# Unit 0 of a selective-scan tower: a first load of four steps' rows, and dt rows on ScalarE's queue

## The edit

For unit 0 the dt parts have semaphores of their own, and ScalarE's queue writes them and loads the decay rows of half 0. SyncE writes the x and B parts, then loads the rows of the first four steps of half 0, then those of the other twelve, then the decay rows and rows of half 1. ScalarE's work for unit 1 (embT, h0) stands between the steps of unit 0's front. In the later units the order of the queues stays, and the waits are split by semaphore.

```diff
-WRITES = 3 * PARTS
+WRITES = 2 * PARTS
+FIRST_Q = 4
...
+        dts_written = [[sem(f"dts_written_{par}_{h}") for h in range(T2)] for par in ("even", "odd")]
+        first_rows = sem("first_rows")
...
# write_decay:
-                                     part[:, XB + h * D:XB + (h + 1) * D]).then_inc(rows_written[par][h], 16)
+                                     part[:, XB + h * D:XB + (h + 1) * D]).then_inc(dts_written[par][h], 16)
# load_decay:
-                    sp.wait_ge(rows_written[par][h], written_count(n))
+                    sp.wait_ge(dts_written[par][h], dts_count(n))
# load_rows:
-                def load(n, first=False):
+                def load(n, first=False, q0=0, q1=Q, loaded=rl_loaded[h]):
...
-                                x = src[par, 0:NPROD, h].rearrange("r (g b q) d -> b r g (q d)", b=NB, q=Q)[b]
-                                sp.dma_start(dst[row:row + NPROD].rearrange("r g q d -> r g (q d)"),
-                                             x[:, PH * e:PH * (e + 1)]).then_inc(rl_loaded[h], 16)
+                                x = src[par, 0:NPROD, h].rearrange("r (g b q) d -> b r g q d", b=NB, q=Q)[b]
+                                sp.dma_start(dst[row:row + NPROD, :, q0:q1].rearrange("r g q d -> r g (q d)"),
+                                             x[:, PH * e:PH * (e + 1), q0:q1].rearrange("r g q d -> r g (q d)")
+                                             ).then_inc(loaded, 16)
...
-            for name in SP_LATE:
+            for name in parts:
                 steps[name](0, first=True)
+            load_rows(0)(0, first=True, q1=FIRST_Q, loaded=first_rows)
+            load_rows(0)(0, first=True, q0=FIRST_Q)
+            load_decay(1)(0, first=True)
             load_rows(1)(0, first=True)
...
# ScalarE:
-            for n, table in ((0, LATE), (1, EARLY)):
-                for t in range(TU):
-                    run(table, n, t, first=(n == 0))
+            def write_first_dt(i, part, e, step):
+                late(act, None, 0).after(e, step)
+                for h in range(T2):
+                    act.dma_start(xs[0, NPROD + i, h],
+                                  part[:, XB + h * D:XB + (h + 1) * D]).then_inc(dts_written[0][h], 16)
+
+            for name in ACT_LATE:
+                late_steps[name](0, True)
+                if name == "ln":
+                    embT(1)
+                elif name == "hi_dt":
+                    write_first_dt(0, HI, "act", "hi_dt")
+                    h0(1)
+                elif name == "mid_dt":
+                    write_first_dt(1, MID, "act", "mid_dt")
+                    write_first_dt(2, LO, "pool", "lo_dt")
+            act.wait_ge(dts_written[0][0], dts_count(0))
+            act.wait_ge(zeroed_dve, 1)
+            for i in range(PARTS):
+                x = xs[0, NPROD + i, 0].rearrange("(g b q) d -> b q g d", b=NB, q=Q)
+                for b in range(NB):
+                    row = PARTS * b + i
+                    act.dma_start(DTR[row:row + NB * PARTS * (Q - 1) + 1:NB * PARTS, 0, 0],
+                                  x[b]).then_inc(decay_rows[0][0], 16)
...
# TensorE, scan_u:
-                if t % Q == 0:
+                if T == 0:
+                    pe.wait_ge(first_rows, READS * 16)
+                elif t % Q == 0 or T == FIRST_Q:
                     pe.wait_ge(rl_loaded[t // Q], rl_count(m))
```

More of the change, by code:

```diff
@@ L279, in written_count, with dts_count @@
             return (n // 2 + 1) * (WRITES * 16)
+        def dts_count(n):
+            return (n // 2 + 1) * (PARTS * 16)
         def rl_count(n):
@@ L818, in step @@
                                 act.wait_ge(rows_written[(n - 1) % 2][h], written_count(n - 1))
+                                act.wait_ge(dts_written[(n - 1) % 2][h], dts_count(n - 1))
                     else:
@@ L864, in _ @@
             EARLY = by_slot(ACT_EARLY, {"embT": embT, "h0": h0})
-            LATE = by_slot(ACT_LATE, {
+            late_steps = {
                 "xnT": xnT, "xm": xm, "cv0": conv0, "silu": silu, "dtx": dt_pre, "na": dt_abs, "e": softplus_exp,
                 "bc": bc, "xt": xt, "hi_xb": split_hi(XB_COLS, "xb"), "ln": softplus_ln,
-                "mid_xb": split_mid(XB_COLS, "xb"), "hi_dt": split_hi(DT_COLS, "dt"), "mid_dt": split_mid(DT_COLS, "dt")})
+                "mid_xb": split_mid(XB_COLS, "xb"), "hi_dt": split_hi(DT_COLS, "dt"), "mid_dt": split_mid(DT_COLS, "dt")}
+            LATE = by_slot(ACT_LATE, late_steps)
             BACK = by_slot(ACT_BACK, {"store": store, "yT": yT, "hnT": hnT} |
```

## The computation

```python
h = emb_table[x] @ proj_w.T                        # x: (64, 256) tokens, D_MODEL = 256
xn = layernorm(layernorm(h), ln_g, ln_b)
x_main, z = split(xn @ W_in.T)
x_conv = silu(causal_conv4(x_main) + conv_b)
dt = softplus(x_conv @ W_dt.T + b_dt)
Bm, Cm = x_conv @ W_B.T, x_conv @ W_C.T            # STATE_DIM = 64
A = -exp(A_log)
def step(s, inp):                                  # 256 steps in sequence, s: (256, 64) for each sequence
    dt_t, xc_t, B_t, C_t = inp
    s = exp(A * dt_t[..., None]) * s + xc_t[..., None] * B_t[:, None, :]
    return s, einsum('bdn,bn->bd', s, C_t) + xc_t * Dp
y = scan(step)
h = h + (y * silu(z)) @ W_out.T + layernorm(h)
h = h + ffn(layernorm(h))                          # 256 -> 1024 -> 256, gelu, products of 16 tokens as low-rank terms
```

## Baseline

| | before |
|---|---|
| median of 3 runs | 841.18 us (839.17 to 847.89) |
| the profiled execution's own time | 841.19 us |
| its span on the slowest core (core 5) | 839.4 us |
| spans of the 8 cores | 831.7 to 839.4 us |
| mean granted TensorE clock, core 5 | 0.932 of 2.4 GHz |
| busy TensorE, VectorE, ScalarE, GpSimd | 724.7 (86%), 618.7 (74%), 500.8 (60%), 485.7 (58%) us |
| DMA traffic | 42.83 MB in 61,903 packets, 51 GB/s over the span |

### One profiled run, no edit

The page is one execution under the profiler, slowest core; times in us unless marked ns, Lnnn a source line. Parts: engine busy times, 40 slices in busy tenths (PEclk is TensorE's granted clock), DMA queues, the critical chain, the costliest instruction groups (busy, mean ns, idle before and its releaser), DMA issues. The chain is left out here.

```text
span 839.4 us, 15481 instructions; the slowest of 8 cores (831.7 to 839.4 us)
## 1 busy us (share of the span) xinstructions
PE 724.7 (86%) x5138; PEld 366.7 (44%) x5138; DVE 618.7 (74%) x1323; ACT 500.8 (60%) x833; POOL 485.7 (58%) x682
## 2 busy tenths in 40 slices
PE   1615889598989998999999998999999998989898
PEld 0402422144544544544544454544454454424467
DVE  2133888697868986889769886899778986698641
ACT  1423766266674778468665777477746866455732
POOL 4052578455865587557756576558855485465420
PEclk9955998698999999999989999999999999989899
DMA  7165013510253013421153013401243025300000
GB/s 189 34 133 75 2 32 87 76 20 7 57 100 53 15 31 90 69 36 33 40 98 56 4 52 82 69 21 32 77 70 48 1 58 103 49 14 1 1 13 13
DMA packets 61903, 42.83 MB, mean 51 GB/s; under 512 B 25760, under 2 KB 57600, under 8 KB 60416
## 3 DMA queue, kind: packets, MB, share of 16 engines
q1 hardware_dynamic: 59440, 37.13, 23.4%
q10 hardware_dynamic: 1872, 4.20, 1.5%
q0 software_dynamic: 512, 0.53, 0.3%
HBM read 22.37 MB, written 19.40 MB: 50 GB/s over the span
## 5 line engine op out<-in xcount | busy, mean ns | idle before, releaser
L653 POOL TENSOR_TENSOR V<-AR,HR 128x256 f32<-128x256 f32 x510 | 367.8, 742 | 250.9 <-DVE HR L1111 228.2
L711 ACT ACTIVATE DT<-DT,ACOL 128x512 f32<-128x512 f32 x255 | 168.3, 660 | 214.4 <-PE DT L1383 213.1
L1111 DVE TENSOR_TENSOR HR<-V,U 128x256 f32<-128x256 f32 x512 | 193.2, 415 | 68.9 <-PE U L1365 45.8
L1104 DVE TENSOR_TENSOR V<-DT,HR 128x512 f32<-128x512 f32 x255 | 175.7, 689 | 70.9 <-ACT DT L711 61.6
L711 ACT ACTIVATE AR<-DT,ACOL 128x512 f32<-128x512 f32 x255 | 173.5, 681 | 31.7 <-PE DT L1383 31.7
L1383 PE MATMUL DT<-DTR,SEL 128*128 128x512 bf16 x510 | 167.3, 402 | 23.8 <-DMA DTR<-rows_x 13.3
L1116 DVE TENSOR_TENSOR HR<-V,U 128x512 f32<-128x512 f32 x256 | 174.2, 680 | 0.0
L1403 PE MATMUL Y<-HR,CS 128*32 128x256 f32 x2048 | 172.0, 409 | 0.0
L1365 PE MATMUL U<-RM,LS 18*128 18x256 bf16 x1024 | 137.0, 282 | 23.9 <-DMA LS<-rows_b 8.6
L1365 PEld LDWEIGHTS U<-RM,LS 18*128 18x128 bf16 x1024 | 39.5, 93 | 140.0 <-issue 62.3
L1383 PEld LDWEIGHTS DT<-DTR,SEL 128*128 128x128 bf16 x510 | 33.5, 98 | 146.9 <-issue 76.8
(11 more groups left out here) (143 smaller groups left out, 738.7 us busy)
## 6 DMA issues: line engine op xcount, KB each, us to landing
RM<-rows_x SPq DMA_DIRECT2D x64, 144.0 KB
LS<-rows_b SPq DMA_DIRECT2D x64, 72.0 KB
rows_x<-HI SPq DMA_DIRECT2D x16, 192.0 KB, 2.3
rows_x<-MID SPq DMA_DIRECT2D x16, 192.0 KB, 2.3
rows_x<-LO SPq DMA_DIRECT2D x16, 192.0 KB, 2.3
DTR<-rows_x SPq DMA_DIRECT2D x96, 32.0 KB, 6.1
W<-in_w ACTq DMA_DIRECT2D x2, 1024.0 KB, 6.6
rows_b<-HI SPq DMA_DIRECT2D x16, 96.0 KB, 2.2
```

The costliest lines, as they stand in the source:

```text
L653: tt(V[:, 0, cols], AR[:, T % A_RING, cols], HR[:, (t - 1) % H_RING, 0, cols], ALU.mult).then_inc(v_pool_done, 1)
L711: return nc.scalar.activation(dst, src, func, **kw)
L1104: tt(V[:, 1], dt_bank(T)[:, :], HR[:, (t - 1) % H_RING, 1], ALU.mult).then_inc(v_done, 1)
L1111: tt(HR[:, t % H_RING, 0, cols], V[:, 0, cols], u_bank(T, 0)[:, cols], ALU.add).then_inc(h_pool_done if g == 0 else h_done, 1)
```

## Timing with the edit

Faster: a run takes 0.62% less time than it did.

The changed kernel takes 837.25 us (median of 9 runs) against 841.81 us before (9 runs); the ratio is 0.9938, 95% interval 0.9912 to 0.9964, so it is faster by 0.6%. Ratios, mean spans and the medians of the experiments go by fast runs alone, as in the changed kernel's one slow run the cores of one die show a granted clock of about 0.81 instead of 0.94 and it took 887.06 us. The time lies in the stated range, but the shift at unit 0's first step, on which the forecast rested, came out much smaller.

What follows compares the result with a forecast made beforehand. The prediction took unit 0's start to be bound by a serial round trip of its rows through HBM. The first DT product's 8.5 us shift was to reach the end: 841.2 - 8.5 = 832.7 us, range 828.5 to 838.5.

Steps and rivals of the forecast that it cites:

- the shift at unit 0's first step: Start of unit 0's scan: first DT product at 63.4 us instead of 71.89, 8.5 us earlier.
- What bounds the start: Before unit 0's scan: rows go to HBM and back as a serial prologue while no engine computes.
- The first rows: Unit 0, first four steps: 216 KB loaded first in place of 864, issued by 57, landing near 59 to 60 us.
- the landing of the decay rows: Unit 0, half 0: decay loads issued by 59 share the engines with the other rows and land between 61 and 66 us.
- the sum: Unit 0's remaining rows and decay rows: all 1,056 KB at 93 GB/s take 11.6 us from 53.
- The steady units: Units after the start: they keep their order, so the whole 8.5 us shift should reach the end.
- The way to the other side: Unit 0: decay packets wait behind rows until about 69 us, scan stalls at step 4, 845 us; slower by over 1% 0.05.

## Afterwards

### Why the prediction named the right direction and missed the main step

The measured gain, 0.6% (the medians differ by 4.6 us), has two causes of about the same size. The scan of unit 0 starts 2.6 us earlier, and would start earlier still if it did not wait for the decay rows (dt's rows, from which TensorE makes the DT product and ScalarE the decay); and at the unit boundaries row and decay loads no longer wait until dt's last write has landed. With unit 0's change alone the mean span of the eight cores fell by 3.3 us, with the new waits in units 1 to 7 alone by 3.8 us, with both by 5.7 us. In the profiled executions the two parts add up: the first decay multiply of VectorE came 2.6 us earlier (73.1 us instead of 75.7), the pauses of its decay multiplies at the seven unit boundaries shrank by 2.4 us together (23.3 instead of 25.7), and the mean span fell by 5.0 us (831.2 instead of 836.2).

What limits the start is the decay load: its packets share the DMA engines with what SyncE loads at the same time, first of all the rows of steps 4 to 15. With these rows and the loads behind them in SyncE's queue held back until the decay rows had landed, and nothing else altered, the first DT product came at 62.8 us instead of 70.4, and the kernel took 827.67 us, 1.9% less than before (ratio 0.9813).

**What bounds the start.** The prediction read the start as a serial round trip through HBM, in which no engine computes, and expected the whole shift there to reach the end. With the later rows held back, the first DT product came 10.2 us earlier than before and the mean span fell by 13.7 us (boundary waits included): the reading holds.

**The first rows.** The rows of the first four steps were to be there near 59 to 60 us. Their last packet ends at 58.7 on the mean and the first U product starts at 61.1, behind VectorE's last memset. This held; but U was not the gate.

**The step that failed: the landing of the decay rows.** The prediction had the decay rows of half 0 and all rows of that half, 1,056 KB, pass at 93 GB/s in 11.6 us from 53, so that the decay rows would land between 61 and 66, and the first DT product start at 63.4. It came at 70.4, outside those bounds on all eight cores (67.4 to 72.1). The trace gives the 7.0 us, means of eight cores. The first row packet starts at 54.7, not 53 (1.7 us). The last decay packet ends 13.3 us later, at 68.0, not 11.6 (1.7 us): 124 KB of the decay load of half 1, which SyncE sends in the same time (from 60.5 to 64.5 us on the slowest core), and some 130 KB of dt writes passed in that time too, and the sum had left them out. The product starts 2.4 us after that packet's end (the sum had nothing for it). And 63.4 was taken below the sum's own 64.6 (1.2 us). The sum also stood on one core, whose first DT product was at 71.89 before; the mean was 73.0. So the shift was 2.6 us on the mean and not 8.5.

The decay loads were also issued later than said, from 57.3 to 61.2 us on the mean and not by 59, as they wait for the dt writes to land, the last of which took 3.6 us from its issue (median of its two DMAs, slowest core). This was not what held the product: with the later rows held back the loads were issued in the same time, and it started at 62.8.

The packets of 512 bytes are no burden in themselves. With the later rows out of the way the decay loads of ScalarE's queue land 2.1 us after issue (6.1 in the changed kernel), their last packet ends at 62.3, and the product follows 0.4 us behind it. Being on another queue did not spare them the rows' traffic. The Trainium skill's page "DMA: Bandwidth & Descriptors", section "Queues, rings and completion order", states this: SyncE and ScalarE each have one ring on each of the same 16 engines, an engine takes turns between its rings, and a semaphore's increment lands only after every earlier write of that engine, across its queues. The trace fits both: the decay packets and the last of the rows both end at 68.0, and the lag from the last decay packet to the product is 2.4 us beside the other loads and 0.4 us without them.

**The steady units.** The prediction said that they "keep their order, so the whole shift should reach the end", and counted nothing there. The order is kept, but a wait is gone: the row load of unit 1 stood 0.74 to 0.94 us behind the last dt write on seven cores and 2.74 us on the eighth, and follows now after 0.10 on all. VectorE's pause between units 0 and 1 fell from 6.4 to 5.1 us, and to 4.3 us with the new waits alone; that is more than the wait itself, and why is not shown. This uncounted part, some 3 us of the mean span, made up for half of the 6 us that were missing at the first step. So it is in part luck that the time, 837.25 us, still fell into the range of 828.5 to 838.5; with unit 0's change alone the kernel took 838.34 us, at the range's very edge. The point forecast of 832.7 missed by 4.6 us, and of the outcomes it was the second that came, within 1% (chance 0.45), not faster by over 1% (0.50).

**The way to the other side.** The prediction's way to no gain was that the packets of half 0's decay rows wait behind the rest of the rows until about 69 us. This happened almost to the number (68.0); the stall at step 4 that was to follow, and 845 us, did not: from the first decay multiply to the fourth it took 8.9 us, against 9.0 before.

### What to carry to other kernels

A second DMA queue took away the wait for issue here, not that for the engines: a small load that gates the next step can be worth holding larger loads back for, even when these are needed soon after (8.0 us of the mean span here). When several inputs gate a step, price the one that lands last, and give it the transfers sent by all queues in that time and its own completion. When a wait is split by semaphore, look for it in the steady loop too; here the seven boundaries gave back 2.4 us together, 1.3 of them at the first.

### What the runs showed of the hardware

Completion is slower in a crowd. From the end of the last packet in the trace's DMA records to the product that waits for it took 0.3 to 0.7 us on the eight cores with the later rows held back, 1.6 to 3.4 us in the changed kernel, and 2.6 to 3.5 us where the rows of half 0 were loaded in one set.

The row loads move little for what they are. In the run that held the later rows back until the decay rows had landed, these 648 KB took 8.3 us from first to last packet, some 80 GB/s (97 GB/s with the 133 KB of half 1's decay rows that passed beside them), while writes to the scratch ran at 261 GB/s in the stretch from 52.5 to 55 us of the changed kernel. These rows go to partitions 0 to 17 and 32 to 49 of SBUF. The Trainium skill's page "SBUF — State Buffer", section "Door 1: The DMA port swizzle", states that bandwidth depends on how many of the 16 ports the partitions reach, and that a partition and the one 32 above it are on the same port; by its table these reach 5 ports, for which its 27.2 GB/s each give an estimate of 136 GB/s. The measured 80 lies below that, and no run here shows whether the ports set it.
